# Row scaling of the second layer's norms and one PSUM evacuation moved to ScalarE, with a fused close of the first layer on VectorE

### What does this kernel compute?

```python
x = L0_attn_inputs                       # 4 x 512 x 128, float32
xn = _layernorm(x)
x = x + _L0_attn_ref(xn, ...) + _L0_ffn_ref(xn, ...)
xn = _layernorm(x)
x = x + _L1_attn_ref(xn, ...) + _L1_ffn_ref(xn, ...)

# _L0_attn_ref: 16 heads of 64
Q, K, V = sigmoid(inputs @ W_Q), sigmoid(inputs @ W_K), inputs @ W_V
KV = einsum('bnhk,bnhv->bhkv', K, V)
den = einsum('bnhk,bhk->bnh', Q, K.sum(axis=1)) + 1e-08
out = (einsum('bnhk,bhkv->bnhv', Q, KV) / den) @ W_fc
z = out + inputs
return (z - mean(z)) * rsqrt(var(z) + 1e-5) * gamma + beta
```

### What was edited?

ScalarE takes the products out of the three PSUM banks, and VectorE copies the key sums of a bank after it. For the second layer's norms VectorE computes a scale and a bias for each row, and ScalarE applies them in one activation a chunk, from `norm_rows`: once after the first layer's loop, and for the second and third part when it comes to the pieces `("x", 1)` and `("x", 2)`. `finish0` is two fused operations a chunk, and beta is added to all of x in the first element.

```diff
--- before.py
+++ after.py
@@ -188,6 +188,8 @@
         nv = sb("nv", [P, 80])
         ny = sb("ny", [P, 80])
         nt = sb("nt", [P, 80])
+        ln_scale = sb("ln_scale", [P, 2 * CPB])
+        ln_bias = sb("ln_bias", [P, 2 * CPB])
         lg = sb("lg", [P, C, E])
         oh = [sb(f"oh{i}", [P, C, E]) for i in range(2)]
         ohb = sb("ohb", [P, C, E], BF16)
@@ -262,6 +264,8 @@
         unit_ps = sem("unit_ps")
         unit_out = sem("unit_out")
         xk_ps, xk_out = sem("xk_ps"), sem("xk_out")
+        xk_set = sem("xk_set")
+        ln_set = sem("ln_set")
         xkT_ps, xkT_out = sem("xkT_ps"), sem("xkT_out")
         den_ps, rd3_set = sem("den_ps"), sem("rd3_set")
         kvw_ps, kvw_out = sem("kvw_ps"), sem("kvw_out")
@@ -696,8 +700,20 @@
             sc.dma_start(selector, const_d[:, K_SEL:K_END]).then_inc(sel_in, 16)
             sc.dma_start(const[:, K_CC:K_SEL], const_d[:, K_CC:K_SEL]).then_inc(rope_in, 16)
+            def norm_rows(b, m, ready):
+
+                sc.wait_ge(ln_set, ready)
+                for i in range(m * CPB):
+                    c = b * CPB + i
+                    last = nc.scalar.activation(xn[:, c, 0:D], x[:, c, :], ACT.Identity, bias=ln_bias[:, i:i + 1],
+                                                scale=ln_scale[:, i:i + 1])
+                    if i % CPB == CPB - 1:
+                        last.then_inc(xn_done[1], 1)
+
             def take_piece(piece):
+                if piece in (("x", 1), ("x", 2)):
+                    norm_rows(piece[1], piece[1], piece[1] + 1)
                 if piece[0] not in ("x", "tr"):
                     return
                 sc.wait_ge(piece_ps, piece_no(*piece))
@@ -779,6 +795,11 @@
                                 sc.wait_ge(y_ps, b)
                             proj_unit(b + 1, i)
+                sc.wait_ge(xk_ps, b + 1)
+                for k in range(3):
+                    u0, m = 3 * k, min(3, PAIRS - 3 * k)
+                    src = bank(4 + k)[:, 0:m * (D + 1)].rearrange("p (u n) -> p u n", u=m)
+                    nc.scalar.activation(xk[:, u0:u0 + m, :], src[:, :, 0:D], ACT.Copy).then_inc(xk_set, 1)
                 units(0, 2)
                 sc.wait_ge(xkT_ps, b + 1)
                 if b >= 1:
@@ -791,6 +812,7 @@
                 nc.scalar.activation(kvw.rearrange("p (a u) d -> p a (u d)", a=2), ps[:, 4:6, :], ACT.Copy).then_inc(kvw_out, 1)
                 units(3, 8)
+            norm_rows(0, 1, 1)
             sc.wait_ge(y_ps, B)
             for piece in FIRST:
                 if piece == ("tr", 0, 0):
@@ -980,6 +1002,7 @@
                     last = nc.tensor.matmul(bank(7)[rows, :], ksB[:, u, :], QT[:, b % 2, u, :],
                                             start=(u < 4), stop=(u >= 4))
                 last.then_inc(den_ps, 1)
+                pe.wait_ge(xk_set, 3 * (b + 1))
                 for u in range(PAIRS):
                     last = nc.tensor.transpose(ps[:, 4 + u // 4, (u % 4) * P:(u % 4 + 1) * P], xk[:, u, :], ident)
                 last.then_inc(xkT_ps, 1)
@@ -1216,9 +1239,10 @@
                 if b == 0:
                     beat(name)
-            def rsqrt(n):
-
-                a, y, t = nv[:, 0:n], ny[:, 0:n], nt[:, 0:n]
+            def rsqrt(n, y=None):
+
+                a, t = nv[:, 0:n], nt[:, 0:n]
+                y = ny[:, 0:n] if y is None else y
                 link(V.tensor_scalar(t.bitcast(I32), a.bitcast(I32), 1, None, ALU.logical_shift_right))
                 link(V.tensor_scalar(y.bitcast(I32), t.bitcast(I32), -1.0, float(0x5f3759df), ALU.mult, ALU.add))
                 for _ in range(3):
@@ -1250,16 +1274,11 @@
                 link(V.tensor_scalar(nv[:, 0:n], mv[:, 0:n, 1], LN_EPS, None, ALU.add))
                 rsqrt(n)
-            def normalise(src, dst, n, done=None, times=1, more=0):
-
+            def normalise(src, dst, n, done=None):
                 moments(src, n)
-                if more:
-                    beat("measured")
-                deviations(n + more)
-                if more:
-                    beat("norm1")
-                standardise(src, dst, n, 0, done, times)
+                deviations(n)
+                standardise(src, dst, n, 0, done)
             CE = [P, C, E]
@@ -1384,9 +1403,18 @@
                     v.wait_ge(gathered[0][q], 16 * CPB)
                 xm = x[:, b * CPB:(b + m) * CPB, :]
                 link(V.tensor_tensor(xm, xm, xs[:, b * CPB:(b + m) * CPB, :], ALU.add))
-                normalise(lambda i: x[:, b * CPB + i, :], lambda i: xn[:, b * CPB + i, 0:D], m * CPB, xn_done[1], m,
-                          more)
-
+                n = m * CPB
+                moments(lambda i: x[:, b * CPB + i, :], n)
+                if more:
+                    beat("measured")
+                if b >= 1:
+                    v.wait_ge(xn_done[1], b)
+                link(V.tensor_scalar(nv[:, 0:n + more], mv[:, 0:n + more, 1], LN_EPS, None, ALU.add))
+                rsqrt(n + more, ln_scale[:, 0:n + more])
+                V.scalar_tensor_tensor(out=ln_bias[:, 0:n], in0=mv[:, 0:n, 0], scalar=-1.0, in1=ln_scale[:, 0:n],
+                                       op0=ALU.mult, op1=ALU.mult).then_inc(ln_set, 1)
+                if more:
+                    beat("norm1")
             def chunk_of_zt(i):
                 return zt[:, i, :]
@@ -1394,18 +1422,23 @@
             def finish0(b):
                 v.wait_ge(y_out, b + 1)
+                at, roots = (0, ny) if b < B - 1 else (CPB, ln_scale)
                 if b < B - 1:
-                    normalise(chunk_of_zt, chunk_of_zt, CPB)
-                else:
-                    standardise(chunk_of_zt, chunk_of_zt, CPB, CPB)
+                    moments(chunk_of_zt, CPB)
+                    deviations(CPB)
                 if b == 0:
                     v.wait_ge(affine_in, 32)
-                g4 = gamma[:].rearrange("p (o d) -> p o d", o=1).broadcast_to([P, CPB, D])
-                b4 = beta[:].rearrange("p (o d) -> p o d", o=1).broadcast_to([P, CPB, D])
-                xb4 = x[:, b * CPB:(b + 1) * CPB, :]
-                link(V.tensor_tensor(zt[:], zt[:], g4, ALU.mult))
-                link(V.tensor_tensor(xb4, xb4, b4, ALU.add))
-                link(V.tensor_tensor(xb4, xb4, zt[:], ALU.add))
+                    link(V.tensor_tensor(x[:], x[:], beta[:].rearrange("p (o d) -> p o d", o=1).broadcast_to([P, C, D]),
+                                         ALU.add))
+                for i in range(CPB):
+                    tick(V.scalar_tensor_tensor(out=zt[:, i, :], in0=zt[:, i, :], scalar=mv[:, at + i, 0:1], in1=gamma[:],
+                                                op0=ALU.subtract, op1=ALU.mult))
+                sync()
+                for i in range(CPB):
+                    xi = x[:, b * CPB + i, :]
+                    tick(V.scalar_tensor_tensor(out=xi, in0=zt[:, i, :], scalar=roots[:, at + i:at + i + 1], in1=xi,
+                                                op0=ALU.mult, op1=ALU.add))
+                sync()
             v.wait_ge(pool_set, 2)
             for b in range(B):
@@ -1420,6 +1453,7 @@
                 for k in range(3):
                     u0, m = 3 * k, min(3, PAIRS - 3 * k)
                     src = bank(4 + k)[:, 0:m * (D + 1)].rearrange("p (u n) -> p u n", u=m)
+                    v.wait_ge(xk_set, 3 * b + k + 1)
                     for par in range(2):
                         rows = slice(DK * par, DK * par + DK)
                         for first4 in (True, False):
@@ -1428,11 +1462,8 @@
                                 c0 = den_row(us[0], par, 0) % 32
                                 sums = src[rows, us[0] - u0:us[-1] - u0 + 1, D:D + 1].broadcast_to([DK, len(us), 3])
                                 tick(V.tensor_copy(ksB[rows, us[0]:us[-1] + 1, c0:c0 + 9:4], sums))
-                    last = V.tensor_copy(xk[:, u0:u0 + m, :], src[:, :, 0:D])
-                    if k < 2:
-                        tick(last)
-                last.then_inc(xk_out, 1)
                 sync()
+                v.sem_inc(xk_out, 1)
                 v.wait_ge(den_ps, b + 1)
                 link(V.tensor_scalar(dsb, bank(7), DEN_EPS, None, ALU.add))
                 link(V.reciprocal(rr, dsb))
```

### Where does the old version spend its time?

One profiled execution on the slowest core, in us unless ns is written; L12 is line 12 of the kernel. 1 busy time (PEld: TensorE's weight loads), 2 busy tenths in 40 slices (PEclk: granted clock), 3 DMA queues, 4 the chain that ended last, 5 costly groups with the idle time before them and its releaser, 6 DMA issues.

```text
span 500.7 us, 9919 instructions
## 1 busy us (share of the span) xinstructions
PE 438.3 (88%) x3391; PEld 303.8 (61%) x3398; DVE 321.7 (64%) x946; ACT 238.3 (48%) x385; POOL 141.8 (28%) x135
## 2 busy tenths in 40 slices
PE   0897989989997998986798779889969999899995
PEld 0777769669674675866734336434548888655443
DVE  5941484789731665798699989667677777500072
ACT  2351250440524554251003645854766666689883
POOL 1200000004724000588377000177710000077720
PEclk9997999999998999999899888997989999999999
DMA  9990000000110221100510000011112323112211
GB/s 261 363 371 2 0 1 1 2 0 28 49 31 21 70 76 53 28 22 22 213 62 0 1 2 0 8 51 50 54 48 64 90 84 85 54 44 55 54 51 56
DMA packets 37672, 31.65 MB, mean 63 GB/s; under 512 B 4224, under 2 KB 35328, under 8 KB 37376
## 3 DMA queue, kind: packets, MB, share of 16 engines
q1 hardware_dynamic: 31616, 22.20, 14.0%
q0 software_dynamic: 3072, 6.30, 4.4%
q10 hardware_dynamic: 2944, 2.59, 1.6%
HBM read 18.75 MB, written 12.32 MB: 62 GB/s over the span
## 4 chain that ended last, share of the span: by engine, by line
PE 62%; DVE 26%; ACT 5%; issue 4%; DMA 3%; ACTq 0%; DVEq 0%
PE ps L836 8%; PE ps L1100 6%; PE ps L469 6%; PE ps L486 6%; PE ps L463 4%; PE ps L969 4%; PE ps L1082 3%; PE ps L1085 3%; PE ps L1012 3%; PE ps L478 3%; DMA arenaA<-in_wfc 3%; PE ps L456 2%; DVE arenaA L1452 2%; ACT arenaA L813 2%; DVE nt L1225 2%
## 5 line engine op out<-in xcount | busy, mean ns | idle before, releaser
L813 ACT ACTIVATE arenaA<-ps 128x1024 f32<-128x1024 f32 x80 | 80.1, 1034 | 28.1 <-PE ps L1085 27.7
L641 POOL DMA_INDIRECT xs<-sorted_y,slot x32 | 31.6, 988 | 126.0 <-DMA sorted_y<-yb 117.3
L727 ACT ACTIVATE arenaA<-ps 128x1024 f32<-128x1024 f32 x32 | 32.8, 1025 | 70.3 <-PE ps L836 70.3
L1100 PE MATMUL ps<-arenaA,arenaC 128*32 128x256 f32 (+2 forms) x640 | 49.0, 403 | 0.0
L635 POOL DMA_INDIRECT sorted_x<-xn,slot x32 | 31.8, 995 | 60.6 <-DVE slot L1342 51.2
L534 DVE TENSOR_TENSOR act<-sg,ps 128x256 f32<-128x256 f32 x62 | 26.1, 421 | 35.0 <-ACT sg L406 34.1
L486 PEld LDWEIGHTS ps<-experts,aT 128*128 128x128 f32 x248 | 34.7, 190 | 20.2 <-issue 19.2
L635 POOL DMA_INDIRECT sorted_x<-xs,slot x16 | 15.8, 985 | 105.8 <-DVE xs L1458 101.2
L486 PE MATMUL ps<-experts,aT 128*128 x248 | 39.1, 280 | 2.5 <-ACT aT L410 2.5
L836 PE MATMUL ps<-high,low 128*128 128x512 f32 x144 | 39.2, 410 | 0.0
L1082 PE MATMUL ps<-arenaA 64*128 64x512 bf16 (+3 forms) x256 | 32.6, 313 | 5.1 <-ACT arenaA L813 2.6
(11 more groups left out here) (200 smaller groups left out, 869.3 us busy)
## 6 DMA issues: line engine op xcount, KB each, us to landing
experts<-in_experts SPq DMA_DIRECT2D x2, 3072.0 KB, 14.6
xb<-sorted_x SPq DMA_DIRECT2D x62, 64.0 KB, 1.8
sorted_y<-yb SPq DMA_DIRECT2D x62, 64.0 KB, 1.6
sorted_x<-zero SPq DMA_DIRECT2D x1, 2496.0 KB, 23.6
sorted_x<-zero SPq DMA_DIRECT2D x1, 1472.0 KB, 16.7
x<-in_x SPq DMA_DIRECT2D x4, 256.0 KB, 6.3
out_x<-x SPq DMA_DIRECT2D x4, 256.0 KB, 2.3
const<-in_const ACTq DMA_DIRECT2D x1, 640.0 KB, 10.5
```

Source lines behind the costliest of these rows:

```text
L641: pool.indirect_dma_start(out=dst(c), out_offset=None, in_=y_dr[l][:, :], in_offset=bass.IndirectOffsetOnAxis(slot[l + k][:, c:c + 1], 0)) ...
L727: nc.scalar.activation(dst, pair_banks(n), fn).then_inc(unit_out, 1)
L813: nc.scalar.activation(pT[:, n % 4, :].rearrange("p (a n) -> p a n", a=2), pair_banks(n), ACT.Exp, scale=float(1.0 / np.sqrt(np.float32(HD ...
L1100: last = nc.tensor.matmul(bank(4 + gi % 2)[VW * hh:VW * hh + VW, q0:q1], v9[:, b * CPB + kc, g, :], pT[:, (gi * NT + t) % 4, c0:c0 + q1 - q0],
```

### How long did it take before?

| what | value |
|---|---|
| time, median of 3 runs | 506.02 us (500.24 to 510.27) |
| the profiled execution's own time | 502.47 us |
| its span | 500.7 us |
| PE busy | 438.3 us (88%) |
| DVE busy | 321.7 us (64%) |
| ACT busy | 238.3 us (48%) |
| POOL busy | 141.8 us (28%) |
| chain that ended last, by engine | PE 62%, DVE 26%, ACT 5%, issue 4%, DMA 3% |

### What did the forecast say?

The prediction took TensorE to set the pace where the change acts, VectorE mattering only where TensorE stands still for it. Its terms, -1.2 - 2.5 + 2.4 + 0.2 = -1.1 us, gave 504.9 us, range 500 to 509.5.

### Did it help?

The kernel now needs 0.71% more time.

The kernel after takes 507.92 us (median of 21 runs, 503.44 to 513.73), the kernel before, on the same chips, 504.84 us (21 runs, 499.50 to 510.83). The ratio is 1.0071, 95% interval 1.0042 to 1.0100: slower by 0.7%, some 3.6 us. Ratios are taken over the fast executions of each kernel, and the profiled execution of after (513.4 us, span 510.8 us) is one of its slow ones, so its positions are read beside the experiments' traces, and sizes come from the ratios.

The account below looks back on a forecast made before the run.

Parts of the forecast that it names:

- the sum itself: TensorE's waits where the change acts, added up: -1.2 - 2.5 + 2.4 + 0.2 = -1.1 us.
- The first part's hand-over to ScalarE adds some 0.2 us: Second layer's norm, first part: giving its row scalings to ScalarE was to cost some 0.2 us.
- 0.95 us back in the third element's denominators: First layer, before the third element's denominators: TensorE's 0.95 us wait for copies out of PSUM was to go.
- 0.2 us in the second's: First layer, second element's denominators: only some 0.2 us back, because beta for all sixteen chunks is added just ahead.
- 2.5 us back at the projections behind the third part of the norm: Second element's projections: nearly all of TensorE's 2.54 us wait for VectorE's copy, behind eight row scalings, was to return.
- Transposes 2.8 us later for the third part's eight rows on ScalarE, of which 2.4 count: Third part's transposes: eight rows at about 0.24 us, after an exponential, start them 2.8 us later; 2.4 counted, part idle anyway.
- The strongest rival named: Wait at third part's transposes lowers TensorE's clock in the dense stage, 2.5 us only partly returned: some 509 us; no own chance.

### Why was the prediction wrong?

The prediction was 504.9 us, 1.1 us below the 506.02 us that three runs of the kernel before had taken; the kernel came out 0.71% slower (0.42 to 1.00%), at 507.92 us. The direction was wrong. That the time lies in the range, 500 to 509.5 us, says little, as the kernel before does so too.

- **The step that failed is the sum itself: it lacks a term.** It added up TensorE's waits at the places the diff touches, on the premise that VectorE matters only where TensorE stands still for it there, and put at nothing what the change does to other work. Where the first element's heads are prepared for the second attention, three engines meet: VectorE rotates and packs the heads, GpSimd splits the second layer's expert weights into high and low parts as soon as they are loaded, and TensorE works through a fixed string of 91 filler products, released by VectorE's steps, before it transposes the packed heads. The main cause of the measured loss is that GpSimd's split moved onto VectorE's rotation. In the profiled execution of after the split began 0.04 us ahead of the rotation instead of 1.68 us behind its start, the rotation took 8.37 us instead of 2.49, and TensorE took the packed heads 5.26 us later. Holding the split alone until the rotation was done, with all else of the change in place, brought the kernel from 1.0071 to 0.9931 of before (0.9900 to 0.9962); the same hold in the kernel before brought nothing (0.9996, 0.9954 to 1.0038); and an earlier split in the kernel before, which lay on VectorE's steps ahead of the rotation, made it slower by itself (1.0164, 1.0090 to 1.0237).
- **"The first part's hand-over to ScalarE adds some 0.2 us": mis-sized.** TensorE's wait for these rows grew by 0.72 us (4.16 to 4.88). The transposes and projections behind it also took 1.07 us more in after, at a lower granted clock, but that is not shown to be the change's doing: in the kernel before with the split held, whose code is the same up to there, TensorE waited 4.16 us, and the same work took 1.24 us more than in before. Together the two left VectorE's rotation 0.64 us of a lead of 2.19 us at the first layer's last outputs, while GpSimd's split, which waits for neither, kept 2.36 us. So the clock of an execution also decides where the split lands: with the third part's rows alone back on VectorE, which leaves the code ahead of the rotation as it is in after, it began 0.83 us behind the rotation's start, and the kernel took 0.9996 of before (0.9964 to 1.0029). With the first part alone back on VectorE it began 1.82 us behind, and the kernel took 0.9982 of before (0.9941 to 1.0023). But with all three norms back the split still landed inside the rotation (a rotation of 5.38 us; 0.9976, 0.9934 to 1.0017), so the hand-over does not decide alone either.
- **0.95 us back in the third element's denominators: right. 0.2 us in the second's: nothing came.** There TensorE waited 1.02 us instead of 0.99, since the beta of all chunks (2.29 us) now stands ahead of VectorE's copies.
- **2.5 us back at the projections behind the third part of the norm: right.** The wait of 2.54 us is gone in after; with the split held in both kernels it is 2.40 us in before and none in after. How much of that the eight row scalings paid for, and how much the shorter close of the first layer, is not shown: with the third part's rows put back on VectorE the wait stayed away, but in that trace VectorE was done with packing the heads 1.24 us before TensorE's first packed transposes, in before 2.10 us after them.
- **Transposes 2.8 us later for the third part's eight rows on ScalarE, of which 2.4 count: right in place, and near in size by luck.** TensorE waited 2.59 us, but the size came about otherwise than in the sum. The transposes need only the first four of the eight rows (they began 1.80 us after the first of them, while all eight took 3.18), and a row was mis-sized, 0.40 us apart and not 0.24: four at 0.40 come near eight at 0.24. The idle time for which 2.8 was cut to 2.4 does not stand in the rows named for it. The copy that 0.24 was taken from had no scale and bias read from memory. The Trainium skill, "ScalarE: Activation LUTs", section "What ACT_TABLE_LOAD costs", puts some 93 ns on each per-row pointer operand, which gives 0.48 us for one such row of 128 (an estimate from its figures); the trace's mean of 0.49 us agrees.
- **The strongest rival named was the wrong one, though its 509 us lies near.** It was a lower clock behind the new wait at those transposes. That wait is still there in the kernel with the split held, which is faster than before, and in the 20 us from some 290 us on the granted clock was 0.83 in both.

Without the collision the change goes the way of the sum, and rather further: with the split held in both, the kernel after took 501.16 us and the kernel before 503.09 us, 1.9 us less, and the two ratios, 0.9931 and 0.9996, differ by 0.65%, some 3.3 us. Their intervals reach 0.3 and 0.4% to either side, so -1.1 us is not excluded.

Left open: how often, and how far, an ordinary execution of either kernel collides, as only one of each was profiled, so that the rotation of 8.37 us is one execution's, while the cost of the collision rests on the hold; and what in the profiled execution of after cost the rest of its time. Behind the first packed transposes it needed 234.7 us, the kernel before 229.9 us, and the kernel with the split held 229.5 us with the same wait of 2.59 us. In the first 120 us of it the granted clock was 0.89 in after, 0.91 in before and 0.93 with the split held. That part was not isolated.

### What carries over to other kernels?

When a change moves one engine's work earlier and another's less, list what a third engine starts on its own as soon as its data has come, and ask beside what it will now run; a margin of 1.7 us that nobody had written down as a wait was worth some 7 us here. A wait that pins such background work behind the critical operation cost nothing that could be measured in the kernel before (0.9996), and brought the changed kernel to 0.9931. And a fixed string of filler work that is released by another engine's progress hands on a delay of that engine even where its result is ready in time, because the string is not shortened: in after the heads were packed at 271.55 us and transposed from 276.08 on, and in the kernel before with the experts loaded one gather earlier they were packed at 269.56 and transposed from 280.78 on.

### What did the runs show of the hardware?

- VectorE and GpSimd stop each other for whole instructions. A two-input operation of VectorE on 128x640 float32 took 0.82 us alone and 2.85 us beside GpSimd's subtraction, one on 80 columns 0.24 and 2.39 us, ending 0.10 us behind GpSimd's instruction; the split's first subtraction in after took 2.81 us, in the kernel with the experts loaded earlier 2.34 to 2.35. The Trainium skill, "SBUF — State Buffer", section "Who interferes with whom", says that a VectorE instruction with two SBUF inputs contends with a GpSimd instruction that reads SBUF, and that the later one is blocked until the first is done; the traces agree with the 2.39 us beside 0.24.
- How the kernel's time scatters may go with this meeting of two engines, but that is not shown: with the split held the ten runs of after lay within 3.3 us (499.04 to 502.37), without it the 21 runs within 10.3 us (503.44 to 513.73); yet the ten runs of before with the split held lay 6.1 us apart (500.46 to 506.53).
- The granted clock of one stretch differs between executions of the same code. The kernel before and the same kernel with the split held do the same up to the split; TensorE waited 4.16 us for the first part's rows in both traces, and the four transposes behind took 0.63 us in one and 1.09 in the other, with a granted clock of 0.91 and 0.81 from 226 to 244 us. From 244 to 266 us it was 0.84 in after, 0.92 in both kernels with the split held and 1.00 in before: in before all of that stretch ran at 2.4 GHz, in the others a part of it at the lower of the two levels, 1.2 GHz.
